# Fourth attention: the turn of the keys put ahead of the output product

**Profiler page.** How to read it: one execution, slowest core, us unless ns; L and a number is a source line. 1 busy time by engine, 2 the same in 40 slices (tenths; PEclk the granted TensorE clock), 3 DMA queues, 4 the chain that set the end, 5 groups by cost and what they waited for, 6 DMA issues and landing times. The chain is left out here.

```text
span 1761.7 us, 24083 instructions
## 1 busy us (share of the span) xinstructions
PE 1439.3 (82%) x8078; PEld 992.9 (56%) x8078; DVE 1052.7 (60%) x2523; ACT 715.0 (41%) x1393; POOL 524.7 (30%) x760
## 2 busy tenths in 40 slices
PE   5999985599999759766777539947989999985997
PEld 3666654355555545442333338425678777874796
DVE  4676754422222253587888462668899898884323
ACT  3454541111111321149888302146667676661110
POOL 1121210000000010101111121648779888861211
PEclk9899996799999879886555559968999999995999
DMA  5000000333332002019999725501110010002782
GB/s 204 1 0 0 0 0 23 87 84 87 100 84 63 1 21 61 10 31 155 181 185 184 165 91 184 155 24 38 40 56 13 25 45 5 1 1 101 271 321 87
DMA packets 182093, 140.33 MB, mean 80 GB/s; under 512 B 143116, under 2 KB 161388, under 8 KB 179692
## 3 DMA queue, kind: packets, MB, share of 16 engines
q1 hardware_dynamic: 175980, 105.13, 24.5%
q0 software_dynamic: 5728, 33.95, 5.5%
q10 hardware_dynamic: 288, 0.00, 0.0%
HBM read 94.09 MB, written 9.31 MB: 59 GB/s over the span
## 5 line engine op out<-in xcount | busy, mean ns | idle before, releaser
L2281 POOL TENSOR_SCALAR qs<-qs,neg_mean,rstdh 128x128 f32<-128x128 f32 x384 | 216.6, 578 | 3.4
L869 PE MATMUL psum<-xT,wgu 128*128 128x512 f32 x384 | 175.0, 599 | 2.2 <-PEq L817 2.2
L2863 DVE TENSOR_REDUCE m<-psum 128x1 f32<-128x1024 f32 x128 | 152.0, 1221 | 28.3 <-PE psum L2787 26.2
L2833 ACT ACTIVATE pi<-psum,nb,sq 128x1024 uint16<-128x1024 f32 x128 | 153.2, 1200 | 20.8 <-POOL nb L2851 19.6
L244 POOL TENSOR_TENSOR rstd<-ve,mhalf 128x4 f32<-128x4 f32 x16 | 16.4, 1024 | 485.9 <-DVE ve L226 485.9
L902 DVE TENSOR_TENSOR hT<-psum,silu 128x512 f32<-128x512 f32 x48 | 33.2, 692 | 184.0 <-ACT silu L892 184.0
L892 ACT ACTIVATE silu<-psum 128x512 f32<-128x512 f32 x48 | 28.7, 597 | 217.7 <-PE psum L869 217.7
L869 PEld LDWEIGHTS psum<-xT,wgu 128*128 128x128 f32 x384 | 73.8, 193 | 76.0 <-issue 73.6
L2787 PE MATMUL psum<-kT,qT 64*128 64x512 bf16 x256 | 76.9, 599 | 27.0 <-ACT pi L2833 24.3
L175 PE MATMUL psum<-ident,norm 128*128 128x128 f32 x144 | 34.7, 432 | 74.6 <-ACT norm L264 65.2
L1801 POOL TENSOR_TENSOR rstdh<-veh,mhalf 128x4 f32<-128x4 f32 x40 | 40.3, 1007 | 184.5 <-DVE veh L1710 184.5
(11 more groups left out here) (375 smaller groups left out, 3220.6 us busy)
## 6 DMA issues: line engine op xcount, KB each, us to landing
experts<-in_L_w SPq DMA_DIRECT2D x16, 608.0 KB, 6.1
wgu<-in_L_gu SPq DMA_DIRECT2D x30, 256.0 KB, 2.7
by_row<-L_comb SPq DMA_DIRECT2D x16, 384.0 KB, 4.3
by_row<-L_comb SPq DMA_DIRECT2D x16, 256.0 KB, 4.2
raw<-in_L_wproj SPq DMA_DIRECT2D x8, 512.0 KB, 3.6
L_outs<-xg SPq DMA_DIRECT2D x31, 128.0 KB, 2.3
wd<-in_L_dn SPq DMA_DIRECT2D x24, 128.0 KB, 2.4
L_wq<-in_L_wq SPq DMA_DIRECT2D x1, 2048.0 KB, 13.3
```

The lines of the kernel that those rows point to most:

```text
L869: last = nc.tensor.matmul(c.psum[:, 2 * half + side, :], wgu[:, u, k, side * P:(side + 1) * P], c.xT[:, k, half * HALF:(half + 1) * HALF], ...
L2281: last = g.tensor_scalar(part, part, neg_mean[:, n % 2, col:col + 1], rstd[:, n % 2, col:col + 1], ALU.add, ALU.mult)
L2833: nc.scalar.activation(pi[:, h % RING2, :], c.psum[:, 2 * ((i * H + h) % 3):2 * ((i * H + h) % 3) + 2, :].rearrange("p b n -> p (b n)"), A ...
L2863: g.tensor_reduce(m[:, h:h + 1], c.psum[:, 2 * ((i * H + h) % 3):2 * ((i * H + h) % 3) + 2, :], XY, ALU.max).then_inc(max_ready, 1)
```

**Starting point.**

| what | before |
|---|---|
| time, median of 3 runs | 1757.62 us (1753.5 to 1761.06) |
| profiled execution, its time | 1763.47 us |
| its span | 1761.7 us |
| TensorE busy, share of the span | 1439.3 us, 82% |
| VectorE busy | 1052.7 us, 60% |
| ScalarE busy | 715.0 us, 41% |
| GpSimd busy | 524.7 us, 30% |
| output products of this stage (L2135), first and last start | 1231.3 and 1594.4 us |
| 1410 to 1450 us: TensorE busy | 39.69 us of 40 |
| 1250 to 1590 us: weight loads of scores (L2102) waiting for the store of queries (L2176) | 5.6 us in 27 waits |

**Reference program.**

```python
ln_out = _ln(hidden_states, ln_w, ln_b)
q = _ln(_fp8_linear_pertensor(ln_out, wq, ...).reshape(b, s, g, hpg, d), qln_w, qln_b)
k = _ln(_fp8_linear_pertensor(ln_out, wk, ...).reshape(b, s, g, d), kln_w, kln_b)
v = _fp8_linear_pertensor(ln_out, wv, ...).reshape(b, s, g, d)
core = _gqa(q, k, v).reshape(b, s, nh * d)          # self attention, 64 tokens
qx = _ln(...wqx...); kx, vx = split(cond @ w_kv_x.T); kx = _ln(kx)
xout = _gqa(qx, kx, vx).reshape(b, s, nh * d)       # attention to the context
catq = _div_clamp_fp8(concatenate([core, xout], -1), proj_smooth)
return einsum('bsi,oi->bso', catq, wproj) * (proj_in_scale * proj_w_scale)
```

**Patch.** In TensorE's list of a round, the turn of the keys of round i-1 goes from behind the output product of round i-4 to ahead of it. No other engine's list changes.

```diff
                     if live(i):
                         for j in range(4):
                             project(i, j)
+                    if live(i - 1):
+                        turn(i - 1, 0)
                     if live(i - 4):
                         output(i - 4)
-                    if live(i - 1):
-                        turn(i - 1, 0)
                     if live(i - 2):
                         turn_probs(i - 2)
                     if live(i - 1):
```

**Effect.** Change in run time: -0.29%.

| what | before | changed |
|---|---|---|
| time, median of 12 runs each | 1759.79 us | 1753.93 us |
| range of these runs | 1753.5 to 1761.99 us | 1750.17 to 1760.13 us |
| ratio, 95% interval | | 0.9971, 0.9958 to 0.9984 |
| span of the profiled execution | 1761.7 us | 1748.4 us |

The change makes the kernel faster by 0.29%, that is about 5.1 us (0.0029 x 1759.79), between 2.8 and 7.4 us by the interval. The two profiled spans lie 13.3 us apart, which is more than the change: the profiled execution of before (1763.47 us) is longer than all of its 12 runs in the table, that of the changed kernel (1750.17 us) is the shortest of its own 12. So the two traces are read round by round, and not by their spans.

The account below looks back on a forecast made before the run. The prediction took TensorE to bound the stage, busy 39.69 of 40 us, with only its waits able to shrink. 0.14 us x 29 rounds = 4 us gave 1753.6 us, 8 in 10 between 1747 and 1760.

Parts of the forecast that it names:

- TensorE bounds the stage, busy 39.69 of 40 us, and only its waits can shrink: Whole stage: TensorE is the limit, work stays the same, so only its waits inside a round of about 12.4 us shrink.
- GpSimd has the keys ready early: Start of a round: GpSimd normalises the keys by about 1383.4, before the output product starts at 1386.24; no new wait.
- The wait of 0.29 us for the bank of the keys: TensorE's last turn of queries began 0.29 us late, at 1390.05, because its bank awaited ScalarE's store of the keys.
- A gain of about 0.16 us per round, 0.14 in the sum: Scores begin at about 1391.65 instead of 1391.81, 0.16 us per round; 0.14 counted, as early rounds may give less.
- 0.14 us in 29 rounds, 4 us in all: Whole kernel: 29 rounds have both an output and a turn; 0.14 us each makes 4 us, or 1753.6 us.
- The add of the output comes later but is hidden: VectorE: the add comes 0.6 us later, hidden in rounds where it waits 1.27 us for the scores.
- The strongest way to a slower kernel: Rounds without VectorE slack, or with late keys, lose about 0.6 us net each; slower by over 0.5% had chance 0.06.
- the prediction's slower kernel: Whole kernel: 16 rounds losing about 0.6 us each would make about 1767 us; slower by over 0.5% had chance 0.06.

**Why the prediction was right, and what it sized wrongly.**

The prediction was 4.0 us less, 1753.6 us; 5.1 us less (2.8 to 7.4) and a median of 1753.93 us were measured. That the two medians lie so close is in part chance: over 12 runs the kernel before stands at 1759.79 us, not at the 1757.62 us from which the prediction counted.

**The main cause.** ScalarE's store of the keys left the chain that sets the length of a round. Before, TensorE turned the keys 0.4 us ahead of the probabilities, so ScalarE was still storing keys (0.78 us) when the probabilities were turned; their copy, the two stores of queries and the scores, which need them, came that much later. With the keys turned ahead of the output product, ScalarE stores them while TensorE is in that product. The copy then follows its turn's first weight load after 0.74 us instead of 0.98, and a round is 0.25 us shorter: 12.15 for 12.40 us in the third unit, 10.65 for 10.89 in the fourth. With TensorE's new order kept and ScalarE alone made to hold the key store until the output product had ended, rounds took 12.48 and 10.97 us and the kernel 0.9998 of before: the order on TensorE gives nothing without the earlier store. With that order kept and ScalarE storing the keys behind the copy, so that the whole store lies in the chain, rounds took 13.29 and 11.72 us. The granted clock of TensorE over these rounds was 1.00 in every trace.

**TensorE bounds the stage, busy 39.69 of 40 us, and only its waits can shrink.** Half right. No instruction is gone (8078 matmuls before and after), and the rounds are shorter by what ScalarE gave back. But what bounded a round was the way from TensorE through ScalarE and back, and the busy share hides most of it. In the 16 rounds from 1382.21 to 1567.70 us (after the change 1373.54 to 1555.15) the time fell by 3.9 us, while TensorE's idle time fell by 0.38 us only (2.03 to 1.65 us) and its busy time by 3.50 us (183.46 to 179.96). The turn of the queries, for one, counts as 1.32 us of busy time before, with a wait of 0.29 us inside, and as 1.04 us after.

**GpSimd has the keys ready early, so their turn, put ahead of the output product, gets no new wait.** Nearly right. Before, weight loads of the turns (L2093) waited for GpSimd twice, 2.3 us in all, over the stage; now eight times, 3.1 us.

**The wait of 0.29 us for the bank of the keys.** Before, TensorE's last turn of queries waited that long until ScalarE had stored the keys. The prediction named it beside the late copy, and said rightly that not the whole of it would come back. With the old order and the keys in another bank that wait vanished, and rounds stayed at 12.38 and 10.89 us: TensorE waited for ScalarE instead, ahead of the values and the scores. Taken away by itself, this wait gave at most 0.02 of the 0.25 us that the change gives. An early key store ends this wait as well, so no run parts the two the other way round.

**A gain of about 0.16 us per round, 0.14 in the sum.** This is the term that was mis-sized; 0.24 to 0.25 us was measured. The prediction placed the copy of the probabilities rightly (0.75 us behind its turn's first weight load, 0.74 measured), but then set copy and stores of queries one behind the other, 0.6 and 1.45 us. In the traces the first store begins 0.49 us after the copy that lasts 0.60, so 0.1 us of each pair runs at once; this could have been read before, where a copy from 1389.83 of 0.59 us stood beside stores from 1390.31. The Trainium skill, ScalarE: Activation LUTs, section "What ACT_TABLE_LOAD costs", states that ACTIVATE instructions that follow each other overlap by about 93 ns. The trace agrees, with 0.11 us (1393.08 + 0.60 - 1393.57).

**0.14 us in 29 rounds, 4 us in all.** The sum, 4 us, lies inside the 2.8 to 7.4 us measured, but in part by luck: each steady round gave more, and fewer rounds were steady. Count the 32 rounds from 0, by VectorE's first instruction on the scores. From round 14 to 30 all 16 rounds gave 0.22 to 0.27 us, 3.9 us together (185.49 to 181.61), where 16 x 0.14 us is 2.2. Of the rounds from 8 to 14, three gave nothing or lost (+0.29, +0.35 and +0.01 us), three gave 0.23 to 0.37, so 0.2 us in all.

The rounds from 0 to 8 are shorter by 5.3 us in the two profiled executions (43.34 to 41.02 us up to round 3, then 73.48 to 70.48). With the others this makes 9.4 us, more than the 7.4 us at the upper end of the interval, so a part of it probably belongs to these two executions and not to the change. With the key store held, the two stretches took 43.62 and 73.54 us, with the old order and the keys in another bank 43.55 and 73.93; with the keys stored behind the copy, where the later rounds are much slower, 42.69 and 71.83. So the store's place does not explain those rounds alone. The granted clock of TensorE differs there: from round 3 to 8 it is 0.95 before, 0.95 with the store held and 0.93 with the keys in another bank, but 0.98 and 1.00 in the two kernels that are shorter (1.00 is the upper level, 2.4 GHz, all the time). For 412 and 411 recorded matmuls TensorE is busy 65.64 us before and 62.74 us after. Whether the clock differs because of the change or by chance is left open.

**The add of the output comes later but is hidden.** Right where VectorE waits for the scores anyway: in the fourth unit that wait fell from 0.60 to 0.78 us to about 0.40, and did not vanish.

**The strongest way to a slower kernel: rounds in which VectorE has no slack and that lose about 0.6 us each.** Such rounds exist: in 9 of the 32 before, VectorE came to the scores without a wait. Of these nine, six were shorter after the change, one was as long, and two lost 0.29 and 0.35 us. In the round that lost 0.35 us VectorE came to the scores without a wait in both traces; in the one that lost 0.29 us it came without a wait before and waited 0.23 us after. Of all 32 rounds only those two lost more than 0.01 us, where the prediction's slower kernel took sixteen.

**What to carry to other kernels.**

Where two engines hand work back and forth, look for what the other engine does between the handing over and the answer: an instruction there, though short and not waited for by name, can lengthen each round (here a store of 0.78 us, by 0.25 us). A busy share near 100% does not rule this out. Moving its input ahead of a long instruction that nobody waits for takes it out of the chain, without any work saved. And a wait that is seen ahead of an instruction is worth its length only if no other wait ends just before it: taking away 0.29 us of waiting for a bank in every round changed the mean rounds by 0.02 us at most.

**What the runs showed of the hardware.**

Two ACTIVATE instructions of ScalarE that follow each other ran 0.11 us at once, in the traces of both kernels and of the three variants. This shortens a chain of three of them by 0.2 us: before, the copy of 0.59 us and two stores of queries, 0.78 us for one (median of 64), took 1.93 us together, from 1389.83 to 1391.76.

VectorE's add of two operands in SBUF (L2338, 128x24) takes 0.18 or 0.19 us in most rounds. After the change one took 2.67 us from 1366.66: it ended at 1369.33, as GpSimd's subtraction of the weights' high part (L2272, 2.37 us from 1366.92) ended at 1369.29. The add is recorded 0.26 us ahead of this subtraction, while GpSimd was still in its normalisation (L2281, 1363.81 to 1366.96). Before, the add took 2.65 us from 1329.91 and 1375.33, beside subtractions from 1330.17 and 1375.59. Where an add began later in a subtraction, it ended with it too: after the change, one of 0.96 us from 1402.78 ended at 1403.74, and the subtraction, 2.38 us from 1401.32, at 1403.70. The Trainium skill, SBUF — State Buffer, section "SBUF: two separate sides", states that VectorE and GpSimd share a pair of ports as an exclusive lock, held for a whole instruction by the one that starts first, which an instruction of VectorE with two SBUF inputs needs against a GpSimd instruction that reads SBUF. The trace agrees: each of these adds began under an instruction of GpSimd and ended with one. The rows also show that such an add did not get in between two instructions of GpSimd that follow each other without a gap.

The round with the 2.67 us, from 1361.27 to 1373.54, is one of the three that gained nothing (12.26 us before, 12.27 after). VectorE came to the next scores without a wait; before, the add from 1375.33 lies in the same round.
